# Scan stage of an early-fusion block: states in PSUM, B and C rows by one transfer, convolution folded into the projection

### Which function is being tuned?

```python
h = jnp.concatenate([_L0_tok_ref(x, ...), txt], axis=1)      # (64, 229, 128); ends in layernorm(h, norm_w, norm_b)
h = h + _L0_attn_ref(_layernorm(h), ...)
h = h + _L0_ffn_ref(_layernorm(h), ...)

def _L0_attn_ref(x, ...):
    skip = x
    xn = (x - mu) * lax.rsqrt(var + EPS) * ln_g + ln_b
    xin, z = jnp.split(xn @ W_proj, 2, axis=-1)
    def direction(u):
        return _ssm(softplus(_causal_dwconv(u, conv_w, conv_b)), ...)
    x1 = direction(xin)
    x2 = jnp.flip(direction(jnp.flip(xin, 1)), 1)
    return x1 * silu(z) + x2 * silu(z) + skip

def _ssm(u, W_x, W_dt, b_dt, A_log, D):
    dt, B, C = jnp.split(u @ W_x, [32, 48], axis=-1)
    delta = softplus(dt @ W_dt + b_dt)
    dA  = exp(delta[..., None] * -exp(A_log))
    dBx = delta[..., None] * B[:, :, None, :] * u[..., None]
    # h = dA * h + dBx over the tokens, 16 states
    return einsum('sbdn,bsn->bsd', hs, C) + u * D

def _L0_ffn_ref(x, W1, b1, W2, b2):
    return tril_apply(gelu(tril_apply(x, W1, b1)), W2, b2)
```

### What was edited?

It rewrites the scan stage. The scans write their states into PSUM; one transfer brings the rows of B and C of a state, already spread over the partitions, in place of a transfer for B and a selecting matmul for C; the product is split by direction. The convolution is folded into the projection (four shifted matmuls with weights W times tap, and an edge correction). The gate z * sigmoid(z) becomes (tanh(z/2) + 1) * z/2. The third norm's matmuls are replaced by a formula from the second's variance. Residual additions go to GpSimd and into TensorE's accumulation, the last softplus step to GpSimd with a ReLU on ScalarE, two biases to ScalarE. The rings of inputs and products grow from two to four, the output's store is issued one step later, and the table BETWEEN is laid anew.

```diff
-        brows = nc.dram_tensor("brows", (2, NS, 2 * S2), F32, kind="Internal").ap()
+        DEEP = 4
+        rows_bc = nc.dram_tensor("rows_bc", (2, NS, 2, 2 * S2), F32, kind="Internal").ap()
...
-        brep = carve(RING, 2, S2)
-        inp = carve(2, 2, S2)
-        state = carve(2, 2, S2)
-        prod = carve(2, 2, S2)
+        bcrep = carve(RING, 2, 2 * S2)
+        inp = carve(DEEP, 2, S2)
+        prod = carve(DEEP, 2, S2)
...
-        BETWEEN = (("xz",), ("conv0", "conv1"), ("gate", "conv2", "conv3"), ("f_center", "su1"), ("f_var", "su2"),
-                   ("f_norm", "su_err"), ("f_1", "su3", "z1"), ("dbc", "z2"), ("dt", "n_center", "split0"),
-                   ("n_var", "f_2", "sd1", "split1"), ("f_add", "n_norm", "txt", "sd2", "split2", "z_arg"),
-                   ("f_T", "k_center", "sd_err", "split3"), ("k_var", "sd3"), ("k_norm", "du"), ("g_center", "z3"),
-                   ("g_var", "z_gate", "g_norm"))
+        BETWEEN = (("gate", "xz0"), ("f_center", "xz1"), ("f_var", "su1"), ("f_norm", "su2", "xz2"), ("f_1", "z1", "tables", "su_err"),
+                   ("f_2", "z_gate", "su3"), ("f_add", "dbc"), ("f_T", "spill", "dt"), ("store", "n_sq", "sd1"),
+                   ("n_var", "sd2"), ("n_norm", "n_bias", "txt", "sd_err"),
+                   ("k_center", "sd3"), ("k_var", "du"), ("k_norm",), ("k_yn",), ())
...
@@ SyncE @@
-                    done(sp, "m_inp", u, n - RING)
-                    sp.dma_start(flat(brep[:, n % RING]), brows[u[1], n:n + 1].broadcast_to((P, 2 * S2))).then_inc(s_brep[n % RING], 16)
+                    done(sp, "m_inp", u, n - RING)
+                    done(sp, "m_prod", u, 2 * (n - RING) + 1)
+                    row = rows_bc[u[1], n:n + 1].rearrange("n t s -> n (t s)")
+                    sp.dma_start(flat(bcrep[:, n % RING]), row.broadcast_to((P, 4 * S2))).then_inc(s_brep[n % RING], 16)
...
@@ GpSimd @@
+                    if name == "k_norm":
+                        pool.tensor_tensor(images(hu(u), NT), images(hc)[:, :, 0:NT], images(skip)[:, :, 0:NT], ALU.add)
+                        pool.tensor_tensor(tu(u), images(hc)[:, :, NT:S], images(skip)[:, :, NT:S], ALU.add).then_inc(sems["k_res"], 1)
...
+                    elif name in ("su3", "sd3"):
+                        pool.tensor_tensor(flat(dst), flat(cv), lg, ALU.add).then_inc(sems[name[:2] + "_out"], 1)
...
@@ TensorE @@
+                    elif name in ("xz0", "xz1"):
+                        j = int(name[2])
+                        for k in range(TAPS):
+                            src = yn[:, :, k:k + S] if j == 0 else yn[:, ::-1, 2 * PADW - k:2 * PADW - k + S][:, :, ::-1]
+                            pe.matmul(ps[:, 5 + 2 * j, 0:S2], wck[:, k], src, start=(k == 0), stop=False)
+                        pe.matmul(images(ps[:, 5 + 2 * j, 0:S2])[:, :, 0:TAPS - 1], ident[:, :], edge, start=False, stop=True).then_inc(sems["xz_mm"], 1)
+                    elif name == "xz2":
+                        pe.matmul(ps[:, 5, 0:S2], wp_f[:, D:2 * D], yn[:, :, PADW:PADW + S], start=True, stop=True).then_inc(sems["xz_mm"], 1)
...
+                        pe.matmul(ps[:, 6, 0:S2], center[:, :], h1, start=True, stop=False)
+                        pe.matmul(o[:, :, 0:NT], center[:, :], images(hu(u), NT), start=False, stop=False)
+                        pe.matmul(o[:, :, NT:S], center[:, :], tu(u), start=False, stop=True).then_inc(sems["f_centered"], 1)
...
-                        pe.matmul(ps[:, 5, 0:S2], w2T, gl, start=True, stop=True).then_inc(sems["f_mm2"], 1)
+                        pe.matmul(ps[:, 6, 0:S2], w2T, gl, start=True, stop=False)
+                        pe.matmul(ps[:, 6, 0:S2], ident[:, :], h1, start=False, stop=False)
+                        pe.matmul(o[:, :, 0:NT], ident[:, :], images(hu(u), NT), start=False, stop=False)
+                        pe.matmul(o[:, :, NT:S], ident[:, :], tu(u), start=False, stop=True).then_inc(sems["f_mm2"], 1)
...
-XX                        last = pe.matmul(ps[:, 2 + k, 0:S2], csel[:, n, :], bcs[:, u[1], k, :], start=True, stop=True)
...
@@ ScalarE @@
+                        sc.activation(x, x, ACT.Relu).then_inc(sems["sp_relu"], 1)
...
+                        sc.activation(cv[:, j], ps[:, 5 + 2 * j, 0:S2], ACT.Identity, bias=cvb).then_inc(sems["xz_out"], 1)
                     elif name == "z1":
+                        sc.activation(lz, z, ACT.Tanh, scale=0.5, bias=bz_half).then_inc(sems["z_tanh"], 1)
+                        sc.activation(z, z, ACT.Identity, scale=0.5, bias=bz_half).then_inc(sems["z_half"], 1)
+                    elif name == "tables":
+                        exp_ln_tables()
...
@@ VectorE @@
+                        dve.scalar_tensor_tensor(zg[:, par], lz, 1.0, ps[:, 5, 0:S2], ALU.add, ALU.mult).then_inc(sems["z_out"], 1)
...
                 def scan(u, n):
-                    done(dve, "m_prod", u, n - 2)
                     done(dve, "m_inp", u, n)
                     for k in range(2):
                         done(dve, "m_decay", u, 2 * n + k)
-                        dve.tensor_tensor_scan(state[:, n % 2, k], ps[:, k, 0:S2], inp[:, n % 2, k], 0.0,
+                        done(dve, "m_prod", u, 2 * (n - 1) + k)
+                        dve.tensor_tensor_scan(ps[:, 2 + k, 0:S2], ps[:, k, 0:S2], inp[:, n % DEEP, k], 0.0,
                                                ALU.mult, ALU.add).then_inc(sems["m_scan"], 1)
...
-                    dve.tensor_tensor(prod[:, n % 2], state[:, n % 2], ps[:, 2:4, 0:S2], ALU.mult).then_inc(sems["m_prod"], 1)
+                    for k in range(2):
+                        done(dve, "m_scan", u, 2 * n + k)
+                        dve.tensor_tensor(prod[:, n % DEEP, k], ps[:, 2 + k, 0:S2], bcrep[:, n % RING, 1, k * S2:(k + 1) * S2],
+                                          ALU.mult).then_inc(sems["m_prod"], 1)
```

More of the change, by code:

```diff
@@ L915, in early_fusion @@
         bxz = carve(2)
-        csel = carve(NS, P, dt=BF16)
+        bz_half = carve(1)
+        wck = carve(TAPS, D)
+        diagT = carve(TAPS, D)
+        tapsum = carve(TAPS)
+        edge = carve(2, TAPS - 1)
+        cvb = carve(1)
+        one_eps = carve(1)
         NW, NB, LG, LB, CB, DTB, DV, B1, B2 = range(9)
-        for n_ in ("n_centered n_squared n_vared n_logged n_rstd n_scaled n_normed n_txt n_txt_out "
+        for n_ in ("n_squared n_vared n_logged n_rstd n_scaled n_normed n_txt n_txt_out "
                    "k_centered k_squared k_vared k_logged k_rstd k_normed k_res "
-                   "g_centered g_squared g_vared g_logged g_rstd g_normed xz_mm xz_out conv_step "
-                   "sp_abs sp_exp sp_one sp_ln sp_err sp_cor su_out dbc_mm dbc_out b_hi b_res b_mid b_lo dt_mm dt_out "
+                   "g_powed g_logged g_rstd g_normed xz_mm xz_out "
+                   "sp_abs sp_exp sp_relu sp_one sp_ln sp_err sp_cor su_out dbc_mm dbc_out dt_mm dt_out "
                    "sd_out du_out "
-                   "z_abs z_exp z_ln z_arg z_sig z_out "
-                   "f_gated f_added f_centered f_squared f_vared f_logged f_rstd f_normed f_mm1 f_gelu f_mm2 f_out f_T f_rows").split():
+                   "z_tanh z_half z_out "
+                   "f_gated f_centered f_squared f_vared f_logged f_rstd f_normed f_mm1 f_gelu f_mm2 f_out f_T f_rows").split():
             sem(n_)
-            W[n_] = 2 * TAPS if n_ == "conv_step" else 1
-        for n_ in ("dbc_mm", "dbc_out", "dt_mm", "dt_out", "sp_abs", "sp_exp", "sp_one", "sp_ln", "sp_err", "sp_cor"):
+            W[n_] = {"xz_mm": 3, "xz_out": 2}[n_] if n_[:2] == "xz" else 1
+        for n_ in ("dbc_mm", "dbc_out", "dt_mm", "dt_out", "sp_abs", "sp_relu", "sp_exp", "sp_one", "sp_ln", "sp_err", "sp_cor"):
             W[n_] = 2
-        for n_ in "m_inp m_c m_decay m_scan m_prod m_sum".split():
+        for n_ in "m_inp m_decay m_scan m_prod m_sum".split():
             sem(n_)
-            W[n_] = 2 * NS if n_ in ("m_decay", "m_scan") else NS
+            W[n_] = 2 * NS if n_ in ("m_decay", "m_scan", "m_prod") else NS
         s_bout = [sem("s_bout0"), sem("s_bout1")]
@@ L971, in ticks3 @@
                         yield c, -1, 0
-                if n > 1 or post:
-                    yield ("sum", 0, n - 2) if n > 1 else ("sum", -1, NS + n - 2)
+                    if c == "tables" and (inner or post):
+                        yield c, 0, 0
         def fusion(eng, run, at_block=lambda: None):
@@ L990, in fusion @@
             run(last, ticks3(norms=False, inner=False, post=True))
-            run(last, (("product", 0, NS - 1), ("sum", 0, NS - 2), ("sum", 0, NS - 1)))
+            run(last, (("sum", 0, NS - 1),))
             run(last, ((c, 0, 0) for c in POST))
@@ L1076, in _ @@
             def _(pool):
-                credit(pool, "sp_one sp_cor b_hi b_res b_mid b_lo du_out m_inp")
-                for z in (txt_rows, xpad.rearrange("p k b n -> p (k b n)"), wdt_pad, diagD, csel):
+                credit(pool, "k_res sp_one sp_cor su_out sd_out du_out m_inp")
```

(158 more changed lines are left out.)

178 lines of the change are left out of this document (59 added, 119 removed).

### What did one profiled run look like?

How to read it: one execution, slowest core, us unless ns; L and a number is a source line. 1 busy time by engine, 2 the same in 40 slices (tenths; PEclk the granted TensorE clock), 3 DMA queues, 4 the chain that set the end, 5 groups by cost and what they waited for, 6 DMA issues and landing times. The chain is left out here.

```text
span 6401.7 us, 101417 instructions
## 1 busy us (share of the span) xinstructions
PE 5107.0 (80%) x30082; PEld 2856.0 (45%) x30082; DVE 4691.5 (73%) x8874; ACT 3617.5 (57%) x5729; POOL 1968.3 (31%) x1119
## 2 busy tenths in 40 slices
PE   8978888888888888888888885777677677777776
PEld 2235555555555555555555551333333333333332
DVE  2037666666676676666766664999999999999997
ACT  4546666556666566665666653555555555555554
POOL 0000000000000011000001004666666666666665
PEclk9989999999999999999999996888888888888888
DMA  9953333233333233332333321333223223233332
GB/s 107 110 63 48 45 45 45 46 46 47 46 48 46 43 46 48 47 46 41 46 45 45 46 37 57 104 104 101 102 100 101 98 101 107 98 100 109 104 101 84
DMA packets 354957, 448.73 MB, mean 70 GB/s; under 512 B 45079, under 2 KB 288704, under 8 KB 354848
## 3 DMA queue, kind: packets, MB, share of 16 engines
q1 hardware_dynamic: 354848, 447.41, 36.4%
HBM read 282.94 MB, written 9.38 MB: 46 GB/s over the span
## 5 line engine op out<-in xcount | busy, mean ns | idle before, releaser
L726 ACT ACTIVATE arena<-ps 128x788 f32<-128x788 f32 (+1 forms) x1024 | 843.0, 823 | 1109.0 <-PE ps L643 1107.6
L1143 POOL TENSOR_TENSOR arena<-arena 128x916 f32<-128x916 f32 x512 | 1125.0, 2200 | 732.8 <-DVE arena L1477 564.4
L1381 ACT ACTIVATE ps<-arena 128x456 f32<-128x456 f32 x1024 | 650.1, 641 | 1050.6 <-DVE arena L1477 1049.2
L830 DVE TENSOR_REDUCE arena<-ps 128x4 f32<-128x788 f32 (+1 forms) x1024 | 994.3, 971 | 186.7 <-PE ps L624 177.0
L1477 DVE TENSOR_TENSOR_SCAN arena<-ps,arena 128x458 f32<-128x458 f32 x1024 | 1078.1, 1093 | 50.0 <-DVE arena L1485 40.0
L521 POOL TENSOR_SCALAR arena<-arena 128x788 bf16<-128x788 f32 x128 | 108.5, 847 | 3055.9 <-DVE arena L806 3055.9
L641 PE MATMUL ps<-arena 96*128 96x197 bf16 (+1 forms) x4096 | 827.6, 256 | 22.8 <-issue 7.0
L643 PE MATMUL ps<-arena 128*128 128x197 bf16 (+1 forms) x4096 | 826.2, 255 | 0.0
L624 PE MATMUL ps<-arena 96*128 96x197 bf16 (+1 forms) x4096 | 543.6, 256 | 195.6 <-DVE arena L830 186.5
L1255 PE MATMUL ps<-arena 128*128 128x458 bf16 x1024 | 298.2, 374 | 407.3 <-DVE arena L1485 407.3
L1485 DVE TENSOR_TENSOR arena<-arena,ps 128x916 f32<-128x916 f32 x512 | 556.6, 1087 | 57.2 <-PE ps L1255 56.2
(11 more groups left out here) (195 smaller groups left out, 8590.8 us busy)
## 6 DMA issues: line engine op xcount, KB each, us to landing
arena<-brows SPq DMA_DIRECT2D x512, 458.0 KB, 3.8
arena<-arena SPq DMA_DIRECT2D x1536, 98.5 KB, 4.2
arena<-in_x SPq DMA_DIRECT2D x192, 196.0 KB, 19.2
out<-arena SPq DMA_DIRECT2D x32, 128.0 KB
out<-arena SPq DMA_DIRECT2D x32, 101.0 KB
brows<-arena SPq DMA_DIRECT2D x32, 57.2 KB, 1.8
arena<-in_txt SPq DMA_DIRECT2D x32, 32.0 KB, 3.4
arena<-in_L_tok_qkv_w SPq DMA_DIRECT2D x4, 192.0 KB
```

The lines of the kernel that those rows point to most:

```text
L726: sc.activation(probs[0:KT[t], ap, t].rearrange("p (a b) n -> p a (b n)", a=2), ps[0:KT[t], 2:4, 0:2 * NT], ACT.Exp).then_inc(sems["a_exp" ...
L830: dve.tensor_reduce(negmax[0:KT[t], ap, t], ps[0:KT[t], 0:2, 0:2 * NT].rearrange("p a (b n) -> p a b n", b=2), AX.X, ALU.max, negate=True) ...
L1143: pool.tensor_tensor(flat(inp[:, n % 2]), flat(du[:, par]), flat(brep[:, n % RING]), ALU.mult).then_inc(sems["m_inp"], 1)
L1381: sc.activation(images(ps[:, k, 0:S2])[:, :, 1:S], images(delta[:, par, k])[:, :, 1:S], ACT.Exp, scale=amat[:, n:n + 1]).then_inc(sems["m_ ...
```

### What were the times without the change?

| | |
|---|---|
| time, median of 3 runs | 6398.84 us (6391.39 to 6407.9) |
| profiled execution | 6403.48 us, span 6401.7 us |
| busy over the span | PE 80%, VectorE 73%, ScalarE 57%, GpSimd 31% |
| scan stage, window 4300 to 5740 us: busy | PE 1020.88, VectorE 1339.18, ScalarE 781.87, GpSimd 953.68 of 1440 us |
| the same window: granted TensorE clock, DMA | 0.88 of full; 0.30 busy, 102 GB/s |
| VectorE in that window, lines L1459, L1437, L1414, L1436, L1428, L1466, L1470, L1467 | 66.2, 40.6, 37.3, 30.7, 28.0, 17.7, 12.4, 4.1 us |

### Faster or slower?

Change in run time: -2.8%.

The kernel after takes 6217.48 us (median of 4 runs, 6205.41 to 6224.55) against 6395.11 us for the kernel before beside it: a ratio of 0.972, 95% interval 0.9695 to 0.9745. It is faster by 178 us, a little over half of the 326 us that were forecast.

What follows compares the result with a forecast made beforehand. VectorE was taken to bound the scan stage: some 57 us of work plus waits of 4 and 5 to 6 us give 66.5 us a unit, saving 10.2 us over 32 units, 326 us: 6070 us, range 5900 to 6270.

Steps and rivals of the forecast that it cites:

- VectorE bounds the stage: Scan stage: VectorE, busy 1339 of 1440 us at 76.7 us a unit, was taken as the bound.
- 57 us of work stay on VectorE: Scan stage, VectorE after the change: 32 scans, 32 half products and a chain near 7 us, some 57 us a unit.
- GpSimd stays near 50 us: Scan stage: GpSimd loses the splits, gains additions and stays under VectorE's 57 us, near 50 us a unit.
- Bunched work on TensorE and ScalarE costs 9 to 10 us: Unit's head: decays waiting for convolution results cost 4 us; ScalarE's bunched softplus, tanh and table loads 5 to 6.
- The row transfers keep up: Transfers of B and C rows: doubled to about 920 KB each, expected to keep up; 3.7 us for 458 KB.
- The lower clock as the way to slower: TensorE, scan stage: longer waits leave matmuls 1.52 us apart, 88 us a unit, about 6760 us; chance of slower 0.09.

### Why was the prediction right in direction and main mechanism, and too high on the gain?

The main cause of the gain is VectorE's relief. Its work fell from 71.3 to 56.6 us a unit of two images, and the unit's time from 76.7 to 71.7; the kernel went from 6395 to 6217 us. The other 9.7 us of the relief came back as idle time of VectorE. It waits for inputs that GpSimd could not form because rows of B and C came late (7.5 us a unit), and for decays that ScalarE could not write because it stood behind convolution results and its own softplus (6.8 us).

- *VectorE bounds the stage.* In part. It was busy 1339 of 1440 us, but when six of its convolution operations were left out of the kernel before, 3.8 us a unit, only 2.0 us came back (65 us in all); its wait for TensorE's copy of the C row rose by 2.0 us. With the change that wait is gone from the trace, since the row comes by transfer.
- *57 us of work stay on VectorE.* Right: 56.6. The scan into PSUM cost 1102 ns, into SBUF 1093; the half product 617 ns busy.
- *GpSimd stays near 50 us.* Right: 949 us in the window over 20.1 units are 47.2.
- *Bunched work on TensorE and ScalarE costs 9 to 10 us.* Of the right kind, and too dear: VectorE waited 6.8 us a unit for decays, and 7.2 to 7.8 us in the runs where rows came earlier through a changed order of issue. With three of four taps left out, 1.5 us of that wait and 66 us of the time went.
- *The row transfers keep up.* This is the step that failed. It priced the rows by how long one takes to land, 3.7 us for 458 KB, and the doubled row indeed lands in 4.5 us at the median. What it left out is when they leave. SyncE issues in order. Each unit it stands 5.4 us at the spill of B and C (the store of both to memory, from which the rows are spread), with the next row behind it, and whatever it issues behind the two stores of the output takes about 6.7 us to issue instead of 0.3 to 0.6. Four buffers for rows don't cover that. VectorE waited 7.5 us a unit for GpSimd, which was forecast as nothing; 7.5 us over 32 units are 240 us. With the spill and the stores one step later and the text load elsewhere, 83 us came back and the wait was 3.8 us; with rows of half the bytes in the old order, 50 us and 3.9 us; with both, 151 us and 2.1 us. So at least 5.4 of the 7.5 us were late rows, from the order and the bytes together.
- *The lower clock as the way to slower.* The time did not go that way: the granted clock of the window was 0.88 before and after. TensorE begins most units at its lower clock (1.53 to 1.68 us from start to start of a matmul), but a unit that began at the full clock waited no less for the decay behind the second convolution result, 3.86 us against 3.57. With the order of issue changed the granted clock rose to 0.91; what share of those 83 us the clock has was not separated.

The sum closes. The forecast had 57 us of work and 9.5 us of waits a unit, 66.5 us; measured were 56.6 us of work, 6.8 us for decays, 7.5 us for GpSimd and 0.6 us for TensorE, together 71.5 of 71.7 us. The late rows, put at nothing, outweigh the 2 to 3 us by which the bunched work was priced too high.

Four things stay open. What the issue behind the stores waits for was not tried: the runs show that it belongs to that place (the text load moved away left the time at 6223 us and gave the 6.7 us to a row) and that it shrinks with the rows' bytes (5.4 us with half of them). The spill and the stores were moved together, so the share of each is not known. The 2.1 us that VectorE still waits for GpSimd with order and bytes both changed fall in a stretch where GpSimd works without a pause, with softplus and residual operations between its inputs; it enters that stretch late, after 3.20 us of waiting for a row, and which of the two counts was not tested. And more buffers for rows were not tried, though the change holds each buffer longer: until VectorE has used the row of C, where before GpSimd's input freed it. SyncE waited 834 of 1440 us for VectorE's products, that is, for such a buffer.

Part of the relief is larger than the work that moved. In the kernel before, VectorE's addition of 64 columns for the residual took 2137 ns, while another addition of 64 columns, also with both inputs in SBUF, took 213 ns. The same addition as the first takes 305 ns on GpSimd in the kernel after. First the two groups of the kernel before, then that of the kernel after:

```profile
L1437 DVE TENSOR_TENSOR arena<-arena 128x64 f32 x19 | 40.6, 2137 | 0.0
L1467 DVE TENSOR_TENSOR arena<-arena 128x64 f32<-128x64 f32 x19 | 4.1, 213 | 0.0
```

```profile
L1098 POOL TENSOR_TENSOR arena<-arena 128x64 f32 x20 | 6.1, 305 | 0.0
```

Beside the slow addition GpSimd was at work on an operation of 2.1 us or more; during the fast one, as at 5023.26 us, it had none. The Trainium skill, "SBUF — State Buffer", section "SBUF: two separate sides", says that a VectorE operation with two SBUF inputs and a GpSimd operation that reads SBUF shut each other out for a whole instruction. The trace agrees, with 2137 ns against 213 ns.

### What carries over to other kernels?

When work is taken from the busiest engine, list what the freed time will wait for next, and price each transfer by when its issuer can send it, not only by how long it takes to land: an in-order issuer that stands at one dependent transfer, or behind a burst of small stores, delays every row behind it. Put dependent transfers and stores behind the rows that are needed sooner. A relief of the busiest engine is worth its full size only as long as no second wait lies close behind it.

### What did the runs show of the hardware?

- A transfer issued right behind the two stores of the output (128 and 101 KB) occupied its issuer for 6.5 to 6.75 us in the window when it was a 32 KB load, and for 6.7 us when the load was moved and a 916 KB row stood there; the same instructions elsewhere took 0.3 to 0.6 us. With rows of 458 KB in the same order the load took 4.6 to 5.5 us, and in the kernel before the row behind the stores took 3.3 us, also with rows of 458 KB ahead; so smaller rows ahead shorten it, and something besides their size counts. What the issuer waits for is not shown. The Trainium skill, "DMA: Bandwidth & Descriptors", section "Issuing engines are not separate DMA queues", calls the time that a sequencer takes to start a transfer usually small beside the transfer; the trace agrees at 0.33 us, against 4.5 us to landing, and not at 6.7.
- The scan's output in PSUM costs nearly the same as in SBUF: 1102 against 1093 ns for 458 columns.
- A VectorE addition of 64 columns with both inputs in SBUF took 2137 ns beside a GpSimd operation and 213 ns without one.
